# An audio tower on one core: the group loops of all engines written out instead of run as hardware loops

## What was changed

Both hardware loops become Python loops, so that the 18 iterations of each engine's `step` and the 21 of POOL's pair of gathers are written out one after the other. s and g are integers there: counts and addresses are constants, `Chain`, `batches`, `moves` and `first` work on integers, and the loops' register instructions and branches are not there. Which instructions work on tiles, their order on each engine, the waits and the DMAs stay as they are.

```diff
@@ -322,7 +322,7 @@
 
             for s in range(3):
                 step(s, nb(s + 1), nb(s), nb(s - 1), nb(s - 2))
-            with eng.Fori(3, GROUPS) as s:
+            for s in range(3, GROUPS):
                 step(s, NB, NB, NB, NB)
             for s in range(GROUPS, GROUPS + 3):
                 step(s, nb(s + 1), nb(s), nb(s - 1), nb(s - 2))
@@ -458,7 +458,7 @@
             gather(0, 1, N, True)
-            with pool.Fori(1, GROUPS + 1) as g:
+            for g in range(1, GROUPS + 1):
                 gather(g * 2 - 1, 0, 128, False)
                 gather(g * 2, 1, 128, False)
```

## The computation

```python
h = _L0_tok_ref(x, ...)                               # 3 frames spliced, 192 -> 128
h = h + _L0_attn_ref(_layernorm(h), W_v, W_theta)     # attention without softmax
h = h + _L0_ffn_ref(_layernorm(h), Wq, bq, keys, w_down_embed, w_up_embed)
h = h + _L1_attn_ref(_layernorm(h), ...)              # causal linear attention, 8 heads of 64
h = h + _L1_ffn_ref(_layernorm(h), ...)               # soft MoE: 8 experts, 2 gates per sequence
```

```python
x = jnp.einsum('nd,nhkd->nhk', q_tok, w_down[indices])
vals = jax.nn.gelu(x) * jax.nn.softmax(best_s, axis=-1)
out = jnp.einsum('nhk,nhkd->nd', vals, w_up[indices])
```

## The kernel as it stood

| | us |
|---|---|
| median of 3 runs | 5397.14 (5383.87 to 5404.12) |
| the profiled execution | 5401.92 |
| its span | 5400.1 |

### One profiled run, no edit

The page is one execution under the profiler, slowest core; times in us unless marked ns, Lnnn a source line. Parts: engine busy times, 40 slices in busy tenths (PEclk is TensorE's granted clock), DMA queues, the critical chain, the costliest instruction groups (busy, mean ns, idle before and its releaser), DMA issues.

```text
span 5400.1 us, 49810 instructions
## 1 busy us (share of the span) xinstructions
PE 2874.7 (53%) x10589; PEld 1772.5 (33%) x10631; DVE 2205.0 (41%) x13273; ACT 1985.3 (37%) x5053; POOL 2619.9 (49%) x2772
## 2 busy tenths in 40 slices
PE   4244454646463644656463655456464646455468
PEld 2022332433242423333232423233242423233245
DVE  4334333444443343444443443344344444334443
ACT  1223333343342433433433433333344334333344
POOL 4565545444545554454545455454545454453540
PEclk7566667777676767777776767677677777777778
DMA  2232222222322222222222222222222222222220
GB/s 88 75 87 78 73 63 82 57 73 65 86 63 76 72 74 70 61 81 63 75 69 80 61 79 75 65 74 63 75 63 85 60 82 72 71 74 58 80 63 5
DMA packets 155456, 379.63 MB, mean 70 GB/s; under 512 B 50602, under 2 KB 66860, under 8 KB 154924
## 3 DMA queue, kind: packets, MB, share of 16 engines
q0 software_dynamic: 135168, 358.12, 23.6%
q1 hardware_dynamic: 20012, 19.10, 1.2%
HBM read 368.62 MB, written 2.79 MB: 69 GB/s over the span
## 4 chain that ended last, share of the span: by engine, by line
PE 27%; issue 25%; another core or an unknown queue 23%; DVE 16%; ACT 8%; DVEq 0%; POOL 0%; DMA 0%; SPq 0%; ACTq 0%; POOLq 0%
PE bank_u L533 6%; DVE ring L1214 4%; PE bank_x L679 3%; PE bank_x L675 3%; PE bank_s L524 3%; ACT ring L860 3%; PE bank_l L609 2%; PE bank_l L617 1%; ACT ht L921 1%; PE bank_l L605 1%; PE bank_l L562 1%; DVE acc L1366 1%; PE bank_l L553 1%; PE bank_l L571 1%
## 5 line engine op out<-in xcount | busy, mean ns | idle before, releaser
L456 POOL DMA_INDIRECT ring<-in_table_dram,idx x2752 | 2617.5, 951 | 2620.7 <-issue 887.9
L860 ACT ACTIVATE ring<-ring,vu 128x128 f32<-128x128 f32 (+1 forms) x2752 | 820.7, 389 | 276.7 <-remote 164.3
L533 PE MATMUL bank_u<-ring,ident 128*128 128x512 f32 (+1 forms) x1376 | 761.2, 703 | 155.3 <-issue 67.2
L1214 DVE CUSTOM_DVE_ANT_0 ring<-ring,bank_q 128x128 f32<-128x128 f32 (+1 forms) x2752 | 609.1, 282 | 428.3 <-issue 373.2
L675 PE MATMUL bank_x<-z3t,w_s 128*128 128x255 f32 (+1 forms) x1408 | 480.6, 479 | 475.3 <-issue 273.6
L921 ACT ACTIVATE ht<-bank_x,b_s 128x255 f32<-128x255 f32 (+1 forms) x704 | 289.5, 463 | 847.5 <-remote 396.8
L675 PEld LDWEIGHTS bank_x<-z3t,w_s 128*128 128x128 f32 x1408 | 316.4, 241 | 615.3 <-issue 352.5
L679 PE MATMUL bank_x<-ht,w_s 128*128 128x255 f32 (+1 forms) x1408 | 398.4, 433 | 179.4 <-ACT ht L921 124.8
L533 PEld LDWEIGHTS bank_u<-ring,ident 128*128 128x128 f32 (+1 forms) x1376 | 310.0, 232 | 511.8 <-issue 403.1
L679 PEld LDWEIGHTS bank_x<-ht,w_s 128*128 128x128 f32 x1408 | 304.5, 224 | 249.6 <-ACT ht L921 137.8
L662 PE MATMUL bank_l<-gd,ones 3*128 3x24 f32 (+1 forms) x44 | 13.1, 381 | 602.4 <-DVE gd L1347 480.6
(11 more groups left out here) (197 smaller groups left out, 4144.6 us busy)
## 6 DMA issues: line engine op xcount, KB each, us to landing
ring<-in_table_dram,idx POOLq DMA_INDIRECT x2752
w_s<-in_w_dram SPq DMA_DIRECT2D x2, 2048.0 KB
x_s<-in_xg_dram SPq DMA_DIRECT2D x21, 191.2 KB
out_dram<-acc SPq DMA_DIRECT2D x21, 127.5 KB
h1p<-h SPq DMA_DIRECT2D x43, 42.5 KB
h<-h2p SPq DMA_DIRECT2D x43, 42.5 KB
ring<-in_pq_w_dram SPq DMA_DIRECT2D x1, 512.0 KB, 4.2
ring<-in_pkeys_dram SPq DMA_DIRECT2D x1, 512.0 KB, 4.2
```

What stands on the lines that cost most here:

```text
L456: pool.indirect_dma_start(ring[0:rows, u, k, :], None, table, bass.IndirectOffsetOnAxis(ap=idx[0:rows, j, c:c + 1], axis=0)).then_inc(gath ...
L533: ins = mm(U[0:rows, :], ident[0:rows, 0:rows], ring[0:rows, u, 4 * c:4 * c + 4, D:ROW], start=(u == 0 and c == 0), stop=(u == UNITS - 1 a ...
L860: ins = act.activation(up, up, ACT.Copy, scale=vu[0:rows, u, k:k + 1])
L1214: ins = dve.tensor_tensor_reduce(w, w, qrep[r, j, :], 1.0, 0.0, ALU.mult, ALU.add, xu[r, k:k + 1])
```

## Timing with the edit

Faster: a run takes 2.0% less time than it did.

The changed kernel takes 5284.18 us (median of 8 runs, 5274.61 to 5294.41) against 5398.7 us (8 runs, 5380.72 to 5411.19) of the kernel before: a ratio of 0.9795, 95% interval 0.9777 to 0.9813. The forecast was 5188 us, with a range from 5000 to 5400. The gain is 115 us where 209 were forecast.

A forecast was written before the change was run, and what follows sets the result against it. The prediction took a loop of waits through DVE's head to bound the kernel. Branch 62 and gates 147 us, other terms 0, made 209 off 5401.9, or 5193; with the median 4.8 below the profiled run, 5188 us, range 5000 to 5400.

The forecast's parts named there:

- slower: Rival: streamed written-out code makes the slow stretches longer on all engines; 5525 us, chance 0.14.
- 5053: Rival "more": the rest of the step shrinks as in step 2 as well, 135 us below 5188; chance 0.15.
- the signs named for being right: No idle before first dots, gates 3 to 14 us, head near 27, L662 idle about 20, q8 about 86, step near 235.
- head: DVE's stretch from a step's end (L1311) to the next `gd`: branch, 16 dots, gates; mean 38.8 us, forecast 27.2.
- What bounds the kernel: A loop of waits between engines through DVE's head; a microsecond off the head takes about one off the step, slope 1.06.
- the last of the things that I said would make the prediction wrong: Head shorter by 12 us with the period unchanged: the slope of 1.06 would be a common cause, not the path.
- slow stretch: Stretch, only while gathers are in flight, in which DVE starts one instruction of any kind about every 0.7 us; cause unknown.
- Branch, 62 us: DVE's stall at 17 taken branches, 3.65 us each, all in the head, removed by straight code.
- Gates, 147 us: Without register work, 9 slow gates chains fall from 27.2 to 12 us, 137, and 9 fast ones give 10.
- Other register work, 0 us: Register work on DVE outside the head and on ACT, PE and SP lies beside waits; 0, best case some 135 us.
- POOL and streaming, 0 us each: POOL's 21 branches between gathers cost nothing; fetching PE's written-out code is covered by its wait for `gd`.
- Only the branch: Rival: gathers set the slow stretches' length, gates don't end sooner, only 62 us gained; 5335 us, chance 0.15.

The follow-up runs named there:

- the kernel without branches: Changed kernel, everything written out, but the group number set in a register at each step's top, so all register work stays; 5336.72 us, 0.9991 to before.
- the hint: Kernel before, loops kept, with a hint at the top of each iteration naming the branch at its end; nothing gained, head 38.2 us for 38.8.
- the set with DVE's registers alone: Changed kernel with the group number in a register on DVE only; 5293.90 us, 0.9915 to before, 46.5 us more than the delayed kernel.
- half of the bytes: Changed kernel with gathers of 512 bytes a row, not 1 KB, from tile 2 on; 5226.88 us, 0.979 to before.
- the kernel with the gates first: Changed kernel with DVE's gates and next tile's normalising before the 16 dots, ACT's query copies moved ahead too; 5206.40 us, 0.9738 to before.

## Review

### Why the prediction was right and wrong

The direction and the range held, and 5284 lies 6 us inside the bounds set for the forecast (5080 to 5290). None of the rivals came true either: the kernel isn't slower, the time isn't the 5335 of the branch alone, and it isn't down at 5053. But the sum behind 5188 did not hold. Its two terms, branch and gates, were not earned as described, and a term put at 0 was; that the time fell inside is in good part luck. Of the signs named for being right, two came (no idle time before the first dot, 85 packets on q8), three came in part (head 30.7 us, PE's wait 23.9, step 238.4), and one missed: the gates were over 14 us in 4 steps. The terms go as follows.

**What bounds the kernel.** The step that failed first is the reading of the head, up to `gd`, as the path ("a microsecond off the head is about a microsecond off the step"). The slope is there again in the changed kernel (1.12, correlation 0.76), but for `gd` it is no price: with the head cut by 23 us the step lost 2 at most, and PE's wait for `gd` came back at its turn and scores. This was the last of the things that I said would make the prediction wrong. It isn't refuted that the time which DVE needs up to `idx` has such a price: `idx` didn't come sooner in that kernel, and in the changed one it came as much sooner as the step got shorter. That a slow stretch on DVE makes both the gates and the step long would explain the slope; this was not shown by itself.

**Branch, 62 us:** at most 14, by the kernel without branches, and none by the hint. The stall itself was read rightly: a hint that names the branch early takes 3 of the 4 us away. The rule of the Trainium skill, "Runtime: NRT & Kernel Launch", section "Instruction fetch mechanics", that a taken branch out of the prefetched window makes the engine wait for a fetch, agrees with this. The rows tell how long the engine stands still, and the runs what that is worth: next to nothing here.

**Gates, 147 us:** their mean did fall by 6.8 us, 122 in 18 steps, but not by the reason given. A long chain was to cost 12 us without register work; it costs 24.6 to 27.3, as before. And of the two kernels in which either DVE or the rest was written out, the one that kept DVE's register work had the shorter gates (9.4 us against 15.3). In the kernel before the additions start 0.02 us after the instruction ahead of them, in a long chain too (915.62 and 915.64); they lay beside it and not behind it. So in a slow stretch a register instruction did not cost DVE as much as a real one, as the prediction had it. That SP's additions took 700 ns said nothing of DVE's. What changed is how often a slow stretch falls on the gates, 4 steps in 18 instead of 9, and what they lost the dots took in part (21.5 for 19.1). Over the other kernels this count goes from 0 to 13, and what sets it was not found.

**Other register work, 0 us:** this is the term that was missed. The kernels with all registers and with none on the other engines differ by 45 us (5336.72 and 5291.49; the latter still with DVE's loop), those with all and with none on DVE by 39 (5336.72 and 5297.77), and the set with DVE's registers alone says 46.5 or more. All three numbers hold the fetching of the register code as well, and in the first two one of the kernels keeps some engines' loops. How it costs was not shown. DVE's register instructions, the chains' 2070 additions and some 1000 others, take 127.5 us in all in the kernel before, so over a third of that time would have to be in nobody's shadow.

**POOL and streaming, 0 us each:** right, as far as the runs show. POOL alone gave 0.9998, and PE, which then fetched its code in each pass, gained.

**The end:** not in the sum. The last steps lay outside the loop and were taken as unchanged, and the part from step 21 on became 27.9 us longer, 18 of these in its head (19.3 us longer gates). Written-out code on DVE isn't the reason: with POOL's loop alone written out the part takes 344.1 us as well, with all registers and no branch 314.1. Step 21's short gates in the trace before, from which the best case of the gates was read, were chance as far as the runs show.

"Only the branch" was the rival with the wrong price and, as far as the runs show, the better premise: the slow stretches lasted as long with and without register work, and with half of the bytes. That the gathers set their length is likely, not shown.

### What to carry to other kernels

A wait with one releaser and a good correlation is still no price: move the awaited instruction alone, as in the kernel with the gates first, before its microseconds go into a sum, and look where the wait goes. Register arithmetic in a long loop is worth counting on DVE, and on the other engines taken together, also where each addition seems to lie beside other work; the stall behind a branch may cost less than it shows. And where an engine has slow stretches that come and go, say what sets their length before pricing anything that stands in them.

### What was not expected of the hardware

The slow stretches of DVE follow POOL's bursts of gathers. In the changed kernel, take the DVE starts that lie under 1.6 us after the start before, and call gathers an unbroken row whose starts lie at most 2 us apart. Those at a distance of about 0.70 or 1.40 us are 1% in the first 10 us of a row (33 of 4716), 19% from 10 to 20 us (288 of 1481), 52% from 20 to 40 us (307 of 591), and 1% from 6 us after the last gather's start on (62 of 5005). Halving the bytes doesn't change their sum. What slows the engine was not found.

The kernel with loops had medians of 5343.1, 5398.7, 5437.7 and 5346.6 us in four sets, 1.8% apart, where the changed one had 5284.2 and 5296.6 in two. So the gain of such a change depends on the set, 2.05% and 2.76% here, and why the looped kernel varies more stays open.
